# Gated cross-attention and FP8 feed-forward: V projected ahead of q and k, and the feed-forward kernel rounded by three engines

**Trace summary.** How to read it: one execution, slowest core, us unless ns; L and a number is a source line. 1 busy time by engine, 2 the same in 40 slices (tenths; PEclk the granted TensorE clock), 3 DMA queues, 4 the chain that set the end, 5 groups by cost and what they waited for, 6 DMA issues and landing times.

```text
span 2289.0 us, 69881 instructions
## 1 busy us (share of the span) xinstructions
PE 2206.5 (96%) x23521; PEld 1901.3 (83%) x23552; DVE 1980.2 (87%) x10284; ACT 1674.2 (73%) x5174; POOL 1741.4 (76%) x2640
## 2 busy tenths in 40 slices
PE   7989999999999999999999999999999999999994
PEld 6778888888888888888888888888888888888873
DVE  6998888889888889888889888889888889888882
ACT  5766777777777777777777777777777777777772
POOL 3666778787778787778787778787778877778865
PEclk9999999999999999999999999999999999999996
DMA  4322223223223223222223223223222223222222
GB/s 155 121 84 75 94 86 101 85 94 103 94 86 101 85 94 103 94 89 98 85 93 103 94 90 98 87 91 103 93 95 93 91 88 103 93 94 94 81 79 74
DMA packets 80916, 215.13 MB, mean 94 GB/s; under 512 B 7088, under 2 KB 13872, under 8 KB 80560
## 3 DMA queue, kind: packets, MB, share of 16 engines
q10 hardware_dynamic: 35712, 130.04, 17.4%
q1 hardware_dynamic: 44848, 80.62, 10.6%
HBM read 189.66 MB, written 20.97 MB: 92 GB/s over the span
## 4 chain that ended last, share of the span: by engine, by line
PE 83%; ACT 6%; DVE 5%; POOL 3%; issue 2%; ACTq 0%; DMA 0%; another core or an unknown queue 0%; POOLq 0%; SPq 0%; DVEq 0%
PE ps_g L381 32%; PE ps_g L406 15%; PE ps_y L518 13%; PE ps_s L457 6%; PE ps_x L497 6%; PE ps_t L471 4%; PE ps_g L414 3%; ACT prob L655 2%; PE ps_g L536 2%; PE ps_x L478 2%; DVE rest L843 2%; DVE top L835 2%; ACT ffn_in L606 1%; ACT v_half L606 1%; ACT prob_t L665 1%
## 5 line engine op out<-in xcount | busy, mean ns | idle before, releaser
L973 POOL TENSOR_SCALAR prob<-prob,row_inv 128x256 f32<-128x256 f32 (+7 forms) x1024 | 433.4, 443 | 472.5 <-DVE row_inv L819 472.5
L835 DVE MAX8 top<-rest 128x8 f32<-128x256 f32 (+6 forms) x2688 | 689.9, 312 | 0.0
L843 DVE MATCH_REPLACE8 rest<-top,rest 128x256 f32<-128x256 f32 (+6 forms) x1792 | 535.4, 310 | 0.0
L655 ACT ACTIVATE prob<-prob,max_bias 128x256 f32<-128x256 f32 (+7 forms) x1024 | 414.3, 414 | 81.8 <-POOL prob L1018 81.7
L1018 POOL TENSOR_TENSOR prob<-scores,prob 128x288 f32<-128x288 f32 (+2 forms) x512 | 432.2, 866 | 2.1 <-ACT prob L644 1.9
L518 PE MATMUL ps_y<-w_out,head_hi 128*128 128x512 f32 x1024 | 389.9, 422 | 10.7 <-POOL head_lo L1007 4.8
L644 ACT ACTIVATE prob<-scores,thr_bias 128x256 f32<-128x256 f32 (+7 forms) x1024 | 347.4, 433 | 25.4 <-DVE thr_bias L849 25.4
L835 DVE MAX8 top<-scores 128x8 f32<-128x256 f32 (+7 forms) x1024 | 241.4, 298 | 133.7 <-ACT scores L632 133.6
L381 PE MATMUL ps_g<-xt_hi,wq_hi 128*128 128x256 f32 x1024 | 313.5, 306 | 0.0
L381 PE MATMUL ps_g<-ct_hi,wk_hi 128*128 128x256 f32 x1024 | 290.5, 284 | 3.0 <-DVE wk_lo L879 3.0
L381 PE MATMUL ps_g<-ct_hi,wk_lo 128*128 128x256 f32 x1024 | 290.6, 284 | 0.0
(11 more groups left out here) (116 smaller groups left out, 5660.8 us busy)
## 6 DMA issues: line engine op xcount, KB each, us to landing
w_out<-w_out_kept ACTq DMA_DIRECT2D x248, 512.0 KB, 3.4
x_in<-in_x SPq DMA_DIRECT2D x32, 512.0 KB, 3.8
res<-in_x SPq DMA_DIRECT2D x32, 512.0 KB, 3.7
out<-res SPq DMA_DIRECT2D x32, 512.0 KB, 2.8
x_in<-in_ctx SPq DMA_DIRECT2D x31, 512.0 KB, 4.0
w_out_kept<-w_out SPq DMA_DIRECT2D x8, 512.0 KB, 3.3
ffn_in<-in_L_xattn_W_proj SPq DMA_DIRECT2D x8, 256.0 KB, 4.0
res<-in_L_xattn_Wq SPq DMA_DIRECT2D x3, 512.0 KB, 5.7
```

Of the source, the lines that this page charges most:

```text
L655: nc.scalar.activation(at, at, ACT.Exp, bias=max_bias[:, b, n:n + 1], scale=SCALE, accum_out=row_sum[:, b, n:n + 1]).then_inc(exp_done, 1)
L835: found[j] = step(nc.vector.max(top[:, b, n, 8 * r:8 * r + 8], found_in(r, j)))
L843: found[j] = step(nc.vector.match_replace(rest[:, R_AT[j]:R_AT[j] + WIDTH[j]], top[:, b, n, 8 * r:8 * r + 8], found_in(r, j), REMOVED))
L973: return nc.gpsimd.tensor_scalar(out_, in_, a, b, ALU.mult, ALU.mult)
```

**Starting point.**

| what | value |
|---|---|
| time, median of 3 (lowest to highest) | 2291.1 us (2290.53 to 2292.04) |
| the profiled execution: its own time, its span | 2291.13 us, 2289.0 us |
| PE busy | 2206.5 us (96%) |
| DVE busy | 1980.2 us (87%) |
| POOL busy | 1741.4 us (76%) |
| ACT busy | 1674.2 us (73%) |
| PE's share of the chain that ended last | 83% |

**Computes.**

```python
x = x + tanh(g_xattn) * xattn(layernorm(x), ctx, Wq, Wk, Wv, W_proj, b_proj)
x = x + tanh(g_ffn)   * ffn(layernorm(x), kernel, input_scale, kernel_scale, bias)

def xattn(index, memory, ...):
    q, k, v = per-head projections of index, memory, memory
    scores = q @ k.T * 64 ** -0.5, causal
    thresh = top_k(scores, 25)[..., -1:]          # 25 = int(0.1 * 256)
    att = softmax(where(scores >= thresh, scores, -inf))
    return concat_heads(att @ v) @ W_proj + b_proj

def ffn(x, kernel, s_in, s_k, bias):              # x in bf16
    x_q = (x.astype(f32) / s_in).astype(float8_e4m3fn)
    k_q = (kernel.astype(f32) / s_k).astype(float8_e4m3fn)
    return (x_q @ k_q * (s_in * s_k)).astype(bf16) + bias
```

**Modification.** In the order of the `ps_g` banks, V comes before q and k in each of its four slots; TensorE projects and ScalarE empties in that order. In slot 5, ScalarE's rounding of `xt_hi` keeps its place behind the copy of q and k. The rounding of the feed-forward kernel goes from VectorE alone to four steps: ScalarE scales a chunk, VectorE finds its grid step, GpSimd adds it and, a slot later, takes it away. The chunks are spread over the eight slots of iteration 1 and the first of iteration 2, and TensorE waits for them at the first feed-forward matmul instead of ahead of iteration 2.

```diff
-G_ORDER = [("qk", 0), ("v", 0, 0),
-           ("qk", 1), ("v", 0, 1),
+G_ORDER = [("v", 0, 0), ("qk", 0),
+           ("v", 0, 1), ("qk", 1),
            ("qk", 2), ("tx", 0), ("tx", 1),
-           ("qk", 3), ("v", 1, 0),
+           ("v", 1, 0), ("qk", 3),
            ("qk", 4), ("tc", 0), ("tc", 1),
-           ("qk", 5), ("v", 1, 1), ("ft",),
+           ("v", 1, 1), ("qk", 5), ("ft",),
...
+        kern_quot = dense[:].rearrange("p t e -> p (t e)").bitcast(F32)
+        kern_step = [quot[:, 0, :], w_out_raw[:, 1, :]]
...
             def ffn(it, t):
                 bank = general(it, ("fm", t))
+                if it == 2 and t == 0:
+                    pe.wait_ge(kern_rounded, EC)
...
+                    if p in V_SLOTS and has_batch(it, 0):
+                        project_v(it, *V_SLOTS[p])
                     if p < 6 and has_unit(it, p + 2):
                         project_qk(it, p)
                     if p == 7 and has_unit(it, 8):
                         project_qk(it, 6)
-                    if p in V_SLOTS and has_batch(it, 0):
-                        project_v(it, *V_SLOTS[p])
...
-            iterations(pe, body, BATCH + 2, lambda: pe.wait_ge(scales_done, 3))
+            iterations(pe, body, BATCH + 2)
...
             def other_work(it, p):
 
-                if p in V_SLOTS and has_batch(it, 0):
-                    half, chunk = V_SLOTS[p]
-                    if half == 1 and static(it) and it == 0:
-                        act.wait_ge(w_split, len(W_CHUNKS))
-                    empty(it, ("v", half, chunk), copy_to(v_half[:, half, chunk, :]))
...
+            def scale_kernel(c):
+                if c == 0:
+                    act.wait_ge(kern_loaded, 16)
+                else:
+                    act.wait_ge(kern_rounded, c)
+                kern16 = grid[:].bitcast(BF16).rearrange("p t e -> p (t e)")
+                nc.scalar.activation(kern_quot, kern16[:, c * E:(c + 1) * E], ACT.Copy,
+                                     scale=scale_inv[:, 1:2]).then_inc(kern_scaled, 1)
...
                     if has_unit(it, p - 1):
                         penalties(it, p, 1)
+                    if p in V_SLOTS and has_batch(it, 0):
+                        half, chunk = V_SLOTS[p]
+                        if half == 1 and static(it) and it == 0:
+                            act.wait_ge(w_split, len(W_CHUNKS))
+                        empty(it, ("v", half, chunk), copy_to(v_half[:, half, chunk, :]))
                     if p < 6 and has_unit(it, p + 2):
                         empty_qk(it, p)
...
+                    if it == 1 and p % 2 == 0:
+                        scale_kernel(p // 2)
...
-            def round_kernel(c):
-
-                if c == 0:
-                    dve.wait_ge(kern_loaded, 16)
-                q, g = quot[:, 0, :], quot[:, 1, :]
-                kern16 = grid[:].bitcast(BF16).rearrange("p t e -> p (t e)")
-                n = step(nc.vector.tensor_scalar(q, kern16[:, c * E:(c + 1) * E], scale_inv[:, 1:2], None, ALU.mult))
-                dve.wait_ge(vec_steps, n)
-                n = step(to_grid(g, q))
-                dve.wait_ge(vec_steps, n)
-                n = step(nc.vector.tensor_tensor(q, q, g, ALU.add))
-                dve.wait_ge(vec_steps, n)
-                n = step(nc.vector.tensor_tensor(w_ffn[:, c, :], q, g, ALU.subtract))
-                dve.wait_ge(vec_steps, n)
+            def kernel_grid(c):
+
+                dve.wait_ge(kern_scaled, c + 1)
+                if c == 2:
+                    dve.wait_ge(w_out_split, PAIRS)
+                to_grid(kern_step[c // 2], kern_quot).then_inc(kern_grid, 1)
...
                     low_chunks(slot_chunks(it, p))
+                    if it == 1 and p % 2 == 1:
+                        kernel_grid(p // 2)
...
-                    if static(it) and it == 1 and p < EC:
-                        round_kernel(p)
-                if static(it) and it == 1:
-                    dve.sem_inc(scales_done, 1)
...
+            def add_kernel_grid(c):
+                pool.wait_ge(kern_grid, c + 1)
+                nc.gpsimd.tensor_tensor(kern_quot, kern_quot, kern_step[c // 2], ALU.add).then_inc(kern_sum, 1)
+
+            def round_kernel(c):
+                pool.wait_ge(kern_sum, c + 1)
+                nc.gpsimd.tensor_tensor(w_ffn[:, c, :], kern_quot, kern_step[c // 2], ALU.subtract
+                                        ).then_inc(kern_rounded, 1)
+
             def while_exponentials(it, parity, p):
 
+                if it == 1 and p % 2 == 1:
+                    add_kernel_grid(p // 2)
+                if PAIRS < PAIRS * it + p <= 2 * PAIRS and p % 2 == 0:
+                    round_kernel((p - 1) // 2 % EC)
```

More of the change, by code:

```diff
@@ L223, in program @@
         x_loaded, c_loaded, res_loaded, stored = sem("x_loaded"), sem("c_loaded"), sem("res_loaded"), sem("stored")
+        kern_scaled, kern_grid, kern_sum, kern_rounded = (sem("kern_scaled"), sem("kern_grid"), sem("kern_sum"),
+                                                          sem("kern_rounded"))
         consts_done, gates_done, scales_done = sem("consts_done"), sem("gates_done"), sem("scales_done")
```

**Forecast.** The prediction took TensorE to set the loop's pace, with VectorE holding it at the start. Its terms, 30 - 8 + 3 = +25 us, were shaded to +22, giving 2313 us, range 2296 to 2325.

**Outcome.** The kernel now needs 1.2% more time.

The changed kernel takes 2316.92 us (median of 3, 2316.81 to 2318.89) against 2291.1 us; the ratio is 1.0115, 95% interval 1.0092 to 1.0138. Its profiled execution has a span of 2314.9 us, 25.9 us more than before.

A forecast was written before the change was run, and what follows sets the result against it.

The forecast's parts named there:

- The loop can only lose: Loop: TensorE sets the pace, idle only 0.45 us a batch, so the change can hardly gain there.
- The 1.05 us lands in front of TensorE's wait for the feed-forward copy: Slot 5: xt_hi's formerly hidden 1.05 us delays ScalarE's feed-forward copy; TensorE's wait grows from 0.45 to about 1.5 us.
- GpSimd slides in step: Slot 5: GpSimd's xt_lo slides too, about in step with TensorE; no separate cost given.
- The other three slots only swap two copies: Slots 0, 1 and 3: two copies swap and end when they ended before; no cost given.
- 29 x 1.05 = +30 us: Slot 5: 1.05 us lost in each of 29 batches having xt_hi and feed-forward together, +30 us.
- -8 us from the rounding: Start: rounding steps move to ScalarE and GpSimd, so up to 8 us of TensorE's idle time go.
- full VectorE: Start, 130 to 200 us: TensorE is busy 59.0 of 70 us, behind a VectorE taken as full.
- +3 us at the first V projection: Start: first V projection waits for weights ready only after the first q and k; about one projection, 3 us, lost.
- The sum: Whole kernel: 30 - 8 + 3 = +25 us, shaded to +22.
- unshaded sum: Whole kernel: the +25 us total before it was shaded to +22.
- The other side: ScalarE and GpSimd run ahead, xt_hi's place costs nothing, start gains 8 us or more: near 2282 us; chance of faster 0.12.

**Why the prediction came out right, and where its terms were off.**

**The main cause.** The kernel became slower because in slot 5 of every batch ScalarE's rounding of `xt_hi`, the high part of the next batch's x (1.05 us), no longer ran beside a projection on TensorE. `xt_hi` may only be overwritten once q and k are projected. When they came first, it was rounded while TensorE projected V; when they came last, it stood behind the slot's last projection and in front of work for which TensorE soon waited. The time from batch to batch went from 68.57 to 69.76 us, 33.3 us over 28 batches; the faster rounding of the feed-forward kernel gave 7.5 us of that back at the start, net of the order's own cost there. Two runs show the cause from both sides: with `xt_hi` alone moved late in the kernel before, the batch took 69.56 us and the kernel 2321.3 us; with slot 5 alone put back in the changed kernel, the batch took 68.68 us and the kernel 2285.0 us.

**The loop can only lose.** Right. The profile before shows TensorE idle 0.45 us a batch, and even that is 0.21 us too much, as one matmul record is missing there; with the rounding alone changed the idle time was 0.24 us and the period did not move (68.57 us).

**The 1.05 us lands in front of TensorE's wait for the feed-forward copy.** Right in size, wrong for the most part in place. The prediction let the whole of it end at the feed-forward matmuls, 0.45 to 1.5 us. In fact TensorE was stopped earlier, by 0.75 us at the product with V, which waits for ScalarE's copy of the transposed probabilities, and the wait at the feed-forward grew by only 0.16 us (0.45 to 0.61 us as shown). The copy of the probabilities comes directly behind `ct_hi` (the rounding of the context, itself directly behind `xt_hi`) in ScalarE's queue, and the prediction named only what came later. The two waits add up to 0.91 us more than before; slot 5 as a whole cost 69.76 - 68.68 = 1.08 us, close to the 1.05 forecast.

**GpSimd slides in step.** Right, and it mattered more than the phrase says. GpSimd's row behind `xt_hi` (the low part of x, the quotient, the probabilities, the low part of the heads) ended 0.05 us before TensorE needed it, in the kernel before as in the changed one (1067.12 against 1067.17 us). So it hid a second path as long as ScalarE's. With `ct_hi` moved behind the feed-forward copy, TensorE's wait for the transposed probabilities went, and the batch still took 69.76 us, as TensorE now waited 0.22 and 0.37 us for GpSimd; with GpSimd's quotient moved ahead as well it took 69.68 us, held by `ct_hi` in front of the heads' copies; only with `ct_hi` in slot 6 did it fall to 68.73 us.

**The other three slots only swap two copies.** Nearly. Having V first in slots 0, 1 and 3 left 68.68 - 68.57 = 0.11 us a batch, 3 us in all. TensorE's V block, now behind the scores, takes about 2.88 instead of 2.75 us, and the q block behind it 1.43 instead of 1.54 us; which small effect makes the rest was not isolated.

**29 x 1.05 = +30 us.** Right in size: with slot 5 alone put back the changed kernel took 31.9 us less (2316.9 to 2285.0 us), 28 x 1.08 = 30 us of it in the 28 full batches and 2 us ahead of the first feed-forward matmul.

**-8 us from the rounding.** Mis-sized. Alone the new rounding gave 14.0 us by the medians (2292.1 to 2278.1 us) and 12.4 us by the profiled spans (2289.0 to 2276.6 us). The prediction counted the 8.0 us of instructions that left VectorE as the most that could be won. Up to the first feed-forward matmul TensorE's idle time fell by 7.7 us, but its busy time for the same matmuls fell by 4.2 us too. Among the waits that went are one of 3.0 us for VectorE to reach the end of iteration 1, of which the prediction had no term, and 2.4 us for the low part of the output weights. The work taken off VectorE, its spreading over more slots and the later place of TensorE's wait were not tried apart. The prediction's "full VectorE" is not what its stretch of 130 to 200 us shows (57.4 of 70 us busy); it holds for 100 to 160 us, where VectorE was busy 58.1 of 60 us.

**+3 us at the first V projection.** The wait was there: 0.30 us before, 3.36 us now. What the order cost at the start is more than that: on top of the rounding alone it moved the first feed-forward matmul by 4.4 us (222.54 to 227.11 us, less the 0.2 us of the missing record). Slot 5 makes 2.0 us of it, since with slot 5 put back that matmul came at 224.87 us, so at most 2.3 us are left for the 3 us of the prediction.

**The sum.** Two misses cancelled, and that was luck. By the profiled spans the order cost 38.3 us beside the rounding alone (2276.6 to 2314.9 us) where the prediction had 33, and the rounding gave 12.4 us where it had 8: 38.3 - 12.4 = 25.9 us stood against 33 - 8 = 25 us. The time fell on the unshaded sum; taking 3 us off to 2313 us had no row behind it. The range was right for a weaker reason than it seemed, since each of the two terms was 4 to 6 us off.

**The other side.** The case in which the kernel ends near 2282 us, with `xt_hi`'s place costing nothing, did not come, but it was a matter of where the queues behind it stand: with `ct_hi` and the quotient moved, the same late `xt_hi` ended at 2287.1 us.

The Trainium skill, page "GPSIMD Engine Reference", section "Elementwise — side-by-side cycle accounting", has an add of two fp32 inputs of 2048 elements take 1.96 times as long on GpSimd as on VectorE. The trace agrees in direction, for a subtraction of 512 elements: the rounding's last step took 1.30 us a chunk on GpSimd and 0.74 us on VectorE, 1.75 times. The move paid all the same; between 100 and 160 us of the kernel before VectorE was busy 58.1 of 60 us and GpSimd 39.0.

**What to carry to other kernels.**

- When two pieces of work on the pacing engine are swapped, ask what the other engines did beside each of them: a piece that depends on the first (here one of 1.05 us) loses its cover when the first becomes the last.
- Follow a delayed instruction along every queue that stands behind it, not only to the first wait seen. Where several paths have the same length, shortening one changes nothing (2316.9 to 2316.7 us with one piece of ScalarE's queue moved), and the wait only gets another name; that says nothing against the cause.
- Judge the parts of a combined change apart: here the rounding was worth -14 us and the order of V +40 us. Projecting V first paid nowhere: even with slot 5 left out of it, the kernel took 2285.0 us, and the rounding alone, with no V moved, made the fastest one, 2278.1 us.
- Count the instructions of a group against what the code issues before reading a wait in front of it: one missing record made a wait of 0.24 us look like 0.45 us.

**What was not expected of the hardware.**

Nothing of the chip itself surprised. One number to keep: 8.0 us of work taken off a nearly full VectorE and spread out gave 12.4 us by the spans, and 4.2 us of that is TensorE's busy time, for 2042 and 2043 recorded matmuls. TensorE's granted clock, 0.93 between 130 and 200 us before, was 0.98 in the changed kernel and 0.95 with the rounding alone, but up to the first feed-forward matmul it was 0.96 with and without the new rounding; how much of the gain is the clock's was not isolated.
